# Two attention layers with local attention and experts: division order, table loads and diagonal value products

**Profile.** How to read it: one execution, slowest core, us unless ns; L and a number is a source line. 1 busy time by engine, 2 the same in 40 slices (tenths; PEclk the granted TensorE clock), 3 DMA queues, 4 the chain that set the end, 5 groups by cost and what they waited for, 6 DMA issues and landing times. The chain is left out here.

```text
span 1855.8 us, 57154 instructions
## 1 busy us (share of the span) xinstructions
PE 1627.1 (88%) x23000; PEld 1020.0 (55%) x23000; DVE 1395.8 (75%) x2796; ACT 1261.0 (68%) x2835; POOL 843.6 (45%) x1326
## 2 busy tenths in 40 slices
PE   3699999999999999568877688674899999999788
PEld 2166666666666666346654466442455555555452
DVE  6599999999999999167755777555788888888343
ACT  3188888888888888358762677532577777777640
POOL 2034434444444444366632666311366666676610
PEclk9599999999999999789998999996799999999987
DMA  3000000000000000311110011102000000000000
GB/s 112 36 15 15 15 18 22 18 15 16 15 16 15 15 16 2 126 33 34 34 31 1 13 34 33 25 0 116 17 29 29 16 28 29 19 26 16 15 27 23
DMA packets 30092, 51.83 MB, mean 28 GB/s; under 512 B 13184, under 2 KB 16754, under 8 KB 29316
## 3 DMA queue, kind: packets, MB, share of 16 engines
q1 hardware_dynamic: 29828, 48.16, 8.1%
HBM read 29.14 MB, written 9.44 MB: 21 GB/s over the span
## 5 line engine op out<-in xcount | busy, mean ns | idle before, releaser
L417 DVE TENSOR_REDUCE mix_part_max<-mix_ps_max 128x1 f32<-128x512 f32 (+3 forms) x1664 | 985.5, 653 | 147.4 <-PE mix_ps_max L304 96.5
L392 ACT ACTIVATE mix_probs<-mix_ps_exp 128x512 f32<-128x512 f32 (+3 forms) x1664 | 830.7, 578 | 174.6 <-PE mix_ps_exp L332 127.1
L304 PE MATMUL mix_ps_max<-mix_KS,mix_QS 72*32 72x512 bf16 (+2 forms) x6656 | 765.6, 380 | 34.4 <-DMA mix_KS<-k_parts 31.1
L332 PE MATMUL mix_ps_exp<-mix_QS,mix_KS 75*32 75x512 bf16 (+3 forms) x6656 | 742.2, 374 | 17.1 <-DMA mix_QS<-mix_m_rows 16.4
L359 PE MATMUL mix_ps_out<-mix_probs,mix_v_head 128*32 128x512 f32 (+3 forms) x3328 | 475.1, 573 | 1.2 <-ACT mix_probs L392 0.9
L304 PEld LDWEIGHTS mix_ps_max<-mix_KS,mix_QS 72*32 72x32 bf16 x6656 | 284.4, 97 | 265.4 <-DVE mix_part_max L417 116.0
L332 PEld LDWEIGHTS mix_ps_exp<-mix_QS,mix_KS 75*32 75x32 bf16 x6656 | 308.2, 98 | 168.2 <-issue 82.1
L235 POOL CAST mix_m_cols<-mix_neg_max 128x4 bf16<-128x4 f32 x128 | 24.0, 188 | 516.6 <-DVE mix_neg_max L423 515.2
L254 POOL TENSOR_TENSOR mix_halves<-mix_outs,mix_lower 64x512 f32<-64x512 f32 x128 | 163.4, 1276 | 10.3
L258 POOL TENSOR_TENSOR heads_out<-mix_halves,mix_lower 32x512 f32<-32x512 f32 x128 | 163.1, 1274 | 10.2
L359 PEld LDWEIGHTS mix_ps_out<-mix_probs,mix_v_head 128*32 128x32 f32 x3328 | 152.1, 112 | 22.4 <-issue 3.6
(11 more groups left out here) (212 smaller groups left out, 1984.0 us busy)
## 6 DMA issues: line engine op xcount, KB each, us to landing
mix_QS<-q_parts SPq DMA_DIRECT2D x96, 96.0 KB
mix_KS<-k_parts SPq DMA_DIRECT2D x96, 96.0 KB
local_v_shift<-local_v SPq DMA_DIRECT2D x62, 128.0 KB, 2.2
mix_QS<-mix_m_rows SPq DMA_DIRECT2D x384, 1.0 KB
q_parts<-proj_parts SPq DMA_DIRECT2D x6, 512.0 KB, 2.8
k_parts<-proj_parts SPq DMA_DIRECT2D x6, 512.0 KB, 2.9
wqkv<-in_wqkv SPq DMA_DIRECT2D x1, 1536.0 KB
xn_kept<-xn SPq DMA_DIRECT2D x1, 1024.0 KB, 4.8
```

What stands on the lines that cost most here:

```text
L304: mm = nc.tensor.matmul(out[r, 0:n], QS[0:ROWS, s, i * P + r.start:i * P + r.stop], KS[0:ROWS, s, key0:key0 + n], start=True, stop=not masked)
L332: mm = nc.tensor.matmul(out[r, 0:n], KS[0:KROWS, s, kb * P + r.start:kb * P + r.stop], QS[0:KROWS, s, c * CH + first * P:(c + 1) * CH], st ...
L392: nc.scalar.activation(probs[:, b % PROB_SLOTS, j, first * P:CH], ps_exp[unit_at[u] % EXP_SLOTS][:, 0:(TPC - first) * P], ACT.Exp, scale=S ...
L417: nc.vector.tensor_reduce(part_max[:, g % 2, j, part:part + 1], ps_max[k % MAX_SLOTS][:, 0:n], AX.X, ALU.max).then_inc(max_taken, 1)
```

**Timings so far.**

- median of 3 runs: 1854.18 us (1852.15 to 1865.88)
- the profiled execution: 1857.55 us, span 1855.8 us, mean granted clock 0.942
- TensorE, VectorE, ScalarE, GpSimd busy: 1627.1, 1395.8, 1261.0, 843.6 us
- L332 matmuls, idle before: 17.1 us, of it 16.4 us for the DMA of m_rows into QS
- L304 matmuls, idle before: 34.4 us, of it 31.1 us for the DMA of k_parts into KS
- L359 matmuls (value products): 475.1 us busy, 3328 instructions

**Computes.**

```python
x = z                                   # 2048 tokens of 128
xn = layernorm(x)
s = attention0(xn)                      # 16 heads of 8, all 2048 keys, + projection + bias + its input
g = silu(ffn0(xn))                      # two layers of: local attention (8 heads of 64, window 64,
x = x + s * g                           #   l2norm, rotary), then a gated feed-forward of 341
xn = layernorm(x)
s = attention1(xn)                      # 16 heads of 8, causal, + projection
g = silu(ffn1(xn))                      # 8 experts, the best 2, and a shared one
out = x + s * g
```

**Patch.**

1. In the local attention, VectorE divides the weighed values of tile i-1 before it rotates the queries of tile i+2, no longer after. In the fill (period -2) the norm of the keys is taken and inverted before the queries, and in period -1 ScalarE squares the keys after it has kept keys and queries.
2. The tables of later stages are loaded on the SyncE queue of the long attentions, one after each step from step 4 on, 20 in the first attention and 18 in the second; the large ones are cut in two to four. The normalised input and its transpose stay in SBUF, and are no longer stored and fetched. The gather stages load nothing.
3. The value products of a diagonal block are cut into six pieces, so that each of the four strips has 320 columns. In the steps that open with a diagonal, all four strips are cleared first, no longer three.

```diff
+DIAGONAL = [(0, 0, 0, 320), (1, 0, 320, 512), (2, 1, 128, 448), (3, 2, 256, 512), (1, 3, 384, 512), (3, 1, 448, 512)]
...
+FIRST_TABLE = 4
+def attention(nc, mem, name, causal, tables):
...
                     load_rows(h + 2)
+                if FIRST_TABLE <= g < FIRST_TABLE + len(tables):
+                    dst, src = tables[g - FIRST_TABLE]
+                    sp.dma_start(dst, src).then_inc(tables_loaded, 16)
+            sp.wait_ge(tables_loaded, 16 * len(tables))
...
-                    if units[four[-1]][2]:
-                        for j in range(1, TPC):
+                    if diagonal:
+                        for j in range(TPC):
                             nc.tensor.matmul(ps_out[VW * j:VW * (j + 1), :], none[:, :],
...
-                for j, u in enumerate(four):
-                    _, kb, first = units[u]
-                    cleared = opens and units[four[-1]][2] and j > 0
-                    mm = nc.tensor.matmul(ps_out[VW * j:VW * (j + 1), first * P:CH], v_head[:, h % 2, kb, :],
-                                          probs[:, b % PROB_SLOTS, j, first * P:CH],
-                                          start=opens and not cleared, stop=ends_step(b), skip_group_check=True)
+                pieces = DIAGONAL if diagonal else [(j, j, 0, CH) for j in range(TPC)]
+                for j, key, q0, q1 in pieces:
+                    mm = nc.tensor.matmul(ps_out[VW * j:VW * (j + 1), q0:q1], v_head[:, h % 2, units[four[key]][1], :],
+                                          probs[:, b % PROB_SLOTS, key, q0:q1],
+                                          start=opens and not diagonal, stop=ends_step(b), skip_group_check=True)
...
 def project(...)
-            if keep[1] is wide:
-                sp.wait_ge(wide_ready, NC)
-            sp.dma_start(keep[0], keep[1][:]).then_inc(kept, 16)
...
 def gather_heads(...)
-        @block.sync
-        def _(sp):
-            for dst, src in loads:
-                sp.dma_start(dst, src).then_inc(loaded, 16)
-            for dst, src in later_loads:
-                sp.dma_start(dst, src).then_inc(later, 16)
-            sp.wait_ge(loaded, 16 * len(loads))
...
 def local_attention(...), GpSimd
                     add("k", i + 2)
+                    if i == -2:
+                        invert("k", 0)
                     add("q", i + 2)
-                    invert("k", i + 2)
+                    if i > -2:
+                        invert("k", i + 2)
                     invert("q", i + 2)
...
 ScalarE
-                if here(i + 2):
+                if here(i + 2) and i != -1:
                     square("k", i + 2)
                 if here(i + 1):
                     keep_k(i + 1)
                     keep_q(i + 1)
+                if i == -1:
+                    square("k", 1)
...
 VectorE
                     rotate("k", i + 2)
-                    rotate("q", i + 2)
                 if here(i - 1):
                     divide(i - 1)
+                if i == -2:
+                    norm("k", 0)
                 if here(i + 2):
-                    norm("k", i + 2)
+                    rotate("q", i + 2)
+                    if i > -2:
+                        norm("k", i + 2)
                     norm("q", i + 2)
...
 linear_out(...)
-        @block.sync
-        def _(sp):
-            if loads:
-                sp.wait_ge(*loads)
...
 layer_buffers(...)
-        (mem.wqkv[:, :, :], a["wqkv"].rearrange("l p n -> p l n")),
-        (mem.rot_cos[:, :, :, :], a["rotary"][0].rearrange("(i p) n d -> p i n d", p=P)),
-        (mem.rot_sin[:, :, :, :], a["rotary"][1].rearrange("(i p) n d -> p i n d", p=P)),
+        *[(mem.wqkv[:, n, :], a["wqkv"][n]) for n in range(DEPTH)],
+        *[(table[:, half * NT // 2:(half + 1) * NT // 2, :, :],
+           a["rotary"][n].rearrange("(i p) n d -> p i n d", p=P)[:, half * NT // 2:(half + 1) * NT // 2, :, :])
+          for n, table in enumerate((mem.rot_cos, mem.rot_sin)) for half in range(2)],
...
 build(...)
+            tables = [(w_proj[:, :], a["w_proj0"]), (b_proj[:, :], a["b_proj0"].partition_broadcast(P))]
+            tables += layer_buffers(a, mem, u) + [(w1[n][:, :], a["w_qkv1"][n]) for n in range(3)]
+            attention(nc, mem, "mix0", False, tables)
...
+        attention(nc, mem, "mix1", True, [(w_out[:, :], a["w_out1"])] + expert_buffers(a, mem, u))
```

More of the change, by code:

```diff
@@ L114, in max_plan @@
     return plan
-def attention(nc, mem, name, causal):
+FIRST_TABLE = 4
+def attention(nc, mem, name, causal, tables):
     units = attention_units(causal)
@@ L182, in attention @@
         out_folded = sem("out_folded")
+        tables_loaded = sem("tables_loaded")
         n_load = 2 * PARTS * 16
@@ L344, in pv @@
                 h = g // NC
-                opens = four[0] == units_before[g]
+                opens, diagonal = four[0] == units_before[g], units[four[-1]][2] > 0
                 pe.wait_ge(exp_taken, unit_at[four[-1]] + 1)
@@ L487, in _, with project @@
             norm.gpsimd(pool)
-def project(nc, mem, name, src, xn, wide, wq, wk, wv, keep, affine=None):
+def project(nc, mem, name, src, xn, wide, wq, wk, wv, affine=None):
     with stage(nc, name) as (ctx, sem):
@@ L507, in project @@
         parts_stored = sem("parts_stored")
-        kept = sem("kept")
         norm = Norm(nc, mem, sem, src, xn)
@@ L521, in _ @@
             sp.wait_ge(parts_stored, 2 * PARTS * 16)
-            sp.wait_ge(kept, 16)
         @block.gpsimd
@@ L591, in _, with gather_heads @@
                                             ALU.subtract).then_inc(third_part, 1)
-def gather_heads(nc, mem, name, out_tok, loads, later_loads=(), later=None):
+def gather_heads(nc, mem, name, out_tok):
     with stage(nc, name) as (ctx, sem):
@@ L604, in gather_heads @@
         divided = sem("divided")
-        loaded = sem("loaded")
         block = ctx.enter_context(nc.Block())
-        @block.sync
-        def _(sp):
-            for dst, src in loads:
-                sp.dma_start(dst, src).then_inc(loaded, 16)
-            for dst, src in later_loads:
-                sp.dma_start(dst, src).then_inc(later, 16)
-            sp.wait_ge(loaded, 16 * len(loads))
         @block.tensor
@@ L1279, in _, with linear_out @@
             add(NC - 1)
-def linear_out(nc, mem, name, src, w, dst, plus=None, bias=None, loads=None):
+def linear_out(nc, mem, name, src, w, dst, plus=None, bias=None):
     with stage(nc, name) as (ctx, sem):
@@ L1766, in build @@
         mem.k_parts_dram = nc.dram_tensor("k_parts", (PARTS, D, T), BF16).ap()
-        xn_dram = nc.dram_tensor("xn_kept", (P, NT, D), F32).ap()
-        wide_dram = nc.dram_tensor("wide_kept", (P, T), F32).ap()
         mem.ones = a["ones"].bitcast(BF16)
@@ L1771, in build @@
         s = sb("s", [P, NT, D])
+        w1 = [sb(f"w1_{n}", [P, D]) for n in range(3)]
         mem.ident = sb("identity", [P, P])
@@ L1779, in build @@
         mem.minus_half = sb("minus_half", [P, NT])
[L1782 to L1794, removed]
@@ L1795, in build @@
-        w1 = [sb(f"w1_{n}", [P, D]) for n in range(3)]
-        with ExitStack() as s0:
-            u = buffers(s0)
+        mem.v_tok = s
+        with ExitStack() as layer0:
+            u = buffers(layer0)
+            xn = u("xn", [P, NT, D])
+            with ExitStack() as s0:
+                u = buffers(s0)
+                zn, wide = u("zn", [P, NT, D]), u("zn_wide", [P, T])
+                w = [u(f"w0_{n}", [P, D]) for n in range(3)]
+                ls = u("ls", [P, 2])
+                load(nc, "x", (x[:, :, :], tiles_of(a["x"])), (mem.ident[:, :], a["ident"]),
+                     (ls[:, 0:1], a["ln_scale0"].unsqueeze(1)), (ls[:, 1:2], a["ln_bias0"].unsqueeze(1)),
+                     *[(w[n][:, :], a["w_qkv0"][n]) for n in range(3)],
+                     *[(m[:, :], a["masks"][n].bitcast(BF16)) for n, m in enumerate(
+                         (mem.ident_bf, mem.hide_later_keys, mem.hide_earlier_queries))])
+                normalise(nc, mem, "ln_x0", x, xn)
+                project(nc, mem, "proj0", xn, zn, wide, *w, affine=(ls[:, 0:1], ls[:, 1:2]))
+            u = buffers(layer0)
@@ L1798, in build @@
             mem.heads_out = u("heads_out0", [P, H * CH])
-            attention(nc, mem, "mix0", False)
-            xn, o, f = u("xn_again", [P, NT, D]), u("xnb", [P, NT, D]), u("f", [P, NT, D])
             w_proj, b_proj = u("w_proj", [P, D]), u("b_proj", [P, D])
[L1802 to L1806, removed]
@@ L1807, in build @@
-            linear_out(nc, mem, "out0", s, w_proj, o, xn, b_proj, (later, 16 * len(later_loads)))
+            tables = [(w_proj[:, :], a["w_proj0"]), (b_proj[:, :], a["b_proj0"].partition_broadcast(P))]
+            tables += layer_buffers(a, mem, u) + [(w1[n][:, :], a["w_qkv1"][n]) for n in range(3)]
+            attention(nc, mem, "mix0", False, tables)
+            o, f = u("xnb", [P, NT, D]), u("f", [P, NT, D])
+            gather_heads(nc, mem, "gather0", s)
```

(11 more changed lines are left out.)

**Predicted.** TensorE, busy in nearly every slice of the second attention, was taken to bound the kernel there. Diagonal 15 + first gather 8 + local periods 24 + fills 2 = 49 us off 1854 us: 1805 us, range 1782 to 1832 us.

**After the run.** Change in run time: -3.8%.

| | before | after |
|---|---|---|
| median | 1859.2 us (4 runs, 1852.15 to 1865.88) | 1789.71 us (4 runs, 1782.52 to 1790.9) |
| ratio after to before | | 0.962, 95% interval 0.957 to 0.967 |
| the profiled execution, its span | 1857.55 us, 1855.8 us | 1788.63 us, 1786.8 us |

The kernel became about 70 us faster, against 49 us predicted. In a later batch on one chip the same pair took 1853.71 and 1790.62 us, a ratio of 0.966 (0.963 to 0.968): 63 us.

The account below looks back on a forecast made before the run.

Parts of the forecast that it names:

- the local term: Local stages: the division (0.69 us) fits into VectorE's gap before rotating queries; 0.75 us for each of 32 periods, 24 us.
- the fills: Start of the two local stages: the reordered fill was counted as 2 us less for the two.
- The first gather: First gather: loading tables during attention removes TensorE's idleness before the projection, 10.67 us down to 2.33 us; 8 us less.
- The diagonal: Second attention: diagonal blocks with 320 columns per strip save 0.33 us in each of 64, 21 us, of which 15 counted.
- The feared loss: Queue carrying rows of maxima: 38 tables each hold the next rows up by 3 us, costing 114 us; 1919 us; slower 0.04.

**Why the prediction was right, and which of its terms were off.**

**The main cause.** The kernel became faster mostly because VectorE's division came out from behind the rotation of the queries in the two local attentions. That edit alone took 31 us off 1852.74 us, and the two stages fell from 355.8 to 321.7 us, 34 of the 69 us between the traces of before and after. Local attention is a pipeline with a fixed order on each engine. Before, TensorE transposed the next queries, VectorE could then rotate those after them (1.27 us from the start of the rotation to that of the division), then divide (0.68 us), and only then could TensorE transpose the divided output, which stood in its queue ahead of the next scores. The chain went from TensorE through VectorE and back once in every period. With the division ahead and nothing else changed, TensorE's wait for it went from 15.5 to 0.5 us in a stretch of 110 us, and a period fell from 9.72 to 8.25 us. That it was this wait is shown from the other side: moving only TensorE's transposes behind the next scores, with VectorE's old order, brought the period to 8.56 us and took 26.6 us off the kernel.

**Right in direction, too small by a quarter: the local term.** The prediction read the two right rows, TensorE's wait for the division (1.25 us each) and VectorE's gap before the rotation, and then sized the gain by the division that fits into the gap: 0.75 us for each of 32 periods and 2 us for the fills, 26 us. The size of the gain per period is the step that failed. In the steady rhythm a period fell by 9.72 - 8.25 = 1.47 us, since a whole detour left the chain: TensorE's full wait went (15.5 us in 12 waits, 1.29 us each), and not only as much as the division is long. What the other 0.2 us are was not traced. The pipeline runs at that rhythm in 12 of the 15 steps between the divisions of a stage (at the end of the first stage of before, divisions come after 5.7, 7.6 and 6.3 us). These 24 steps became 35.1 us shorter in the two traces, the last three of each stage 0.8 us longer, and what stands ahead of the first division 1.7 us shorter in the two stages together, which is the fill as forecast. Together that is the 35.3 us by which the two stages fell.

**The first gather: 8 us forecast, 12.8 us measured.** The idle time of TensorE before the projection fell as read, from 10.67 to 1.35 us. Not counted was what followed: after 10.2 to 12.3 us of idleness the projection ran at a granted clock of 0.71 to 0.79 in the five traces with the loads in the gather and took 8.8 to 9.8 us; after 1.35 us, in the three traces without them, the clock was 1.00 and it took 7.0 us. After shorter idleness this did not hold each time: behind the second gather, with loads and 2.3 to 3.6 us of idleness, the projection took 8.6 us in three traces (clock 0.80 or 0.81) and 7.0 us in two (clock 1.00). The second gather gave 1.8 us more, where the prediction took its 2.33 us of idleness for the bottom; without loads it is 1.35 us. With the tables put back into the gathers the changed kernel took 1806.27 us, with the tables early 1790.62 us.

**The diagonal: 15 us forecast, 10.8 us measured.** The prediction took 0.33 us off each of 64 diagonal blocks, 21 us, and counted 15. A block of 320 columns on each strip does hold TensorE for 0.54 us: 56 of the 64 run through in the trace of after, and half of them take 0.541 us or less. But the old price of 0.87 us was read from a block of four full key tiles, whose eight products all have 512 columns, and no diagonal block of before held TensorE alone that long. Three things took from the 21 us.

First, the uneven block did not always cost its widest strip: in the trace of before, matmuls of other work start between the products of every one of the 64. This is the timeline of before, TensorE alone, where a block of 512 to 128 columns is followed by scores:

```profile
1729.10 0.65 PE L359 MATMUL mix_ps_out<-mix_probs,mix_v_head 128*32 128x384 f32 x6
1729.33 0.38 PE L332 MATMUL mix_ps_exp<-mix_QS,mix_KS 75*32 75x512 bf16 x1
1729.42 0.48 PE L359 MATMUL mix_ps_out<-mix_probs,mix_v_head 128*32 128x384 f32 x1
1729.54 0.38 PE L332 MATMUL mix_ps_exp<-mix_QS,mix_KS 75*32 75x512 bf16 x1
1729.55 0.38 PE L304 MATMUL mix_ps_max<-mix_KS,mix_QS 72*32 72x512 bf16 x1
1729.59 0.59 PE L359 MATMUL mix_ps_out<-mix_probs,mix_v_head 128*32 128x512 f32 x1
```

Scores (L332, L304) start, on strips that are done, while the block's last product (L359, 512 columns, 1729.59) has yet to start: the strips drift apart, and part of the waste was filled already. The Trainium skill, page "TensorEngine Tiling (Array Packing)", section "Key Properties", says that the tiles of the array operate independently; the rows above agree.

Second, the sum left out the fourth clear. In the 16 blocks that open a chunk (the first of each head), the strip with 512 columns is now cleared too; by an estimate from rows of before, such a matmul takes 0.215 us of its strip (16 score matmuls of 512 columns on four strips from 1734.33 to 1735.19 us), which leaves these blocks 0.11 us of the 0.33, and all 64 about 17.6 us. So TensorE's busy time in the second attention fell by 16.1 us between the two traces, and by 14.8 us in the mean of the four traces with the six pieces against the four without. That this is what the prediction counted is luck: it gave the two more pieces as the reason, and the block of pieces takes no longer than its columns say.

Third, 4 us came back as idle time: TensorE's wait for the split maxima, which come from VectorE and GpSimd (busy 357 and 295 us in this stage before and after), went from 8.8 us, in all four traces without the pieces, to between 13.9 and 14.3 us with them. That leaves 10.8 us, the stage's mean over four traces with the pieces (467.6 us) against four without (478.4 us). The group of TensorE's transposes of these maxima, in the second attention of before (x count | busy, mean ns | idle before, releasers):

```profile
L320 PE MATMUL mix_ps_exp<-identity_bf,mix_m_cols 128*12 128x128 bf16 x64 | 14.3, 223 | 9.7 <-POOL mix_m_cols L242 8.8 <-ACT mix_probs L392 0.9
```

The same group in after:

```profile
L330 PE MATMUL mix_ps_exp<-identity_bf,mix_m_cols 128*12 128x128 bf16 x64 | 14.3, 223 | 13.9 <-POOL mix_m_cols L252 13.9
```

**The feared loss did not come.** The strongest way to a slower end was that 38 tables hold up the rows of maxima on their queue. TensorE's idle time for these rows was 16.4 us before and 16.5 us after, and the first attention took 721.28 and 721.56 us.

**Part of the 69 us between the two traces cannot be put down to the change.** The experts' code is the same and none of its tables was late, yet the stage took 75.4 us before and 69.1 us after. Over eight traces it took 69.0 to 76.4 us, at granted clocks of 0.91 to 0.81: with the tables early 69.0, 69.1 and 73.8 us, with them late 69.1, 70.7, 70.8, 75.4 and 76.4 us. The sum without this stage is 63 us, which is also what the pair showed on one chip (1853.71 and 1790.62 us): local attentions 35, tables 14.6 (first gather and projection 12.8, second gather 1.8), diagonal 10.8 us, and some 2 us that no run assigns. Against the forecast of 49 us the local term and the gathers gave 9 and 7 us more and the diagonal 4 us less, so the errors partly cancelled.

**What stays open.** Moved alone, the tables took only 4.9 us off by the median of ten runs (1835.06 to 1856.16 us), though in the fastest, which was traced, the first gather and its projection were as short as in the whole change; with the other parts in place they took 15.7 us off. The ten order by the granted clock of the whole execution, from 0.951 in the fastest to 0.938 in the slowest, and against executions of before at the same clock they are some 8 to 10 us shorter (1840.77 us against 1850.27 to 1852.48 us at 0.946, 1856.16 against 1864.63 us at 0.938). So the median hides part of the gain; in which stage the slower ones lost their clock was not seen.

**What to carry to other kernels.**

In a software pipeline of several engines with fixed orders, size a reordering by the chain it cuts (here 1.47 us of a period), not by the length of the instruction that is moved (0.69 us); the wait in front of the next period's first work is the row to read (here 1.25 to 1.29 us of TensorE), and the periods to multiply by are those at the steady rhythm (24 of 32). Loads that a stage must issue itself can cost twice: the idle time (here 10.67 us against 1.35 us), and the granted clock of the matmuls right after it (9.5 us of projection against 7.0 us). Work of uneven widths on column strips that run on their own is worth less to even out than its columns say, when the strips already start the next work early (14.8 us of busy time for 64 blocks here, and not 21 us). And a row that is to give the price of a block must be shown to be that block: a merged row of a timeline shows one shape, and the groups by shape show all.

**What the hardware showed that was not expected.**

The column strips of TensorE do not wait for each other at the end of a block; matmuls of other work ran between the products of all 64 uneven blocks of before (one in the timeline above). And a stage of some 70 us with unchanged instructions took 69.0 to 76.4 us, with a granted clock of 0.91 to 0.81, over eight traced executions, of kernels that differ ahead of it: the two levels, 1.2 and 2.4 GHz, change at other points of the same work. In the trace of before the clock fell at 1812.9 us, behind 7.9 us of which TensorE was busy 6.5 us, and the stretches of 10 us from 1820 to 1840 us were at 0.50 and then at 1.00:

```profile
1820.00:1830.00 10.00, 10.00 (x13) 2.28 (x11) 1.38 (x2) 0.60 (x1) 0.00 (x0) 0.50 0.00 0
1830.00:1840.00 10.00, 10.00 (x26) 3.16 (x26) 4.64 (x7) 0.60 (x1) 0.00 (x0) 1.00 0.10 28
```

In both TensorE was busy all the time, with 13 and 26 matmuls; those of the experts' output with 128 rows and 512 columns (L1523) took 1142 ns in the mean in the first and 684 ns in the second. The Trainium skill, page "TensorE: Matmul & The Clock Gate", in the part on the clock gate, section "What's actually happening", says that the number of matmuls that run before the full clock is granted varies between runs of the same kernel. Two traces of the changed kernel agree with that, in the middle of a kernel and not at its start: this stage took 69.14 us in one, at a granted clock of 0.89, and 73.77 us in the other, at 0.85.
